# Graph layers on one Trainium2 core: rows split into two float32r parts instead of three bf16 parts, with the count table widened on chip

**Trace summary.** The page is one execution under the profiler, slowest core; times in us unless marked ns, Lnnn a source line. Parts: engine busy times, 40 slices in busy tenths (PEclk is TensorE's granted clock), DMA queues, the critical chain, the costliest instruction groups (busy, mean ns, idle before and its releaser), DMA issues. The chain is left out here.

```text
span 4639.7 us, 67064 instructions
## 1 busy us (share of the span) xinstructions
PE 3615.1 (78%) x23091; PEld 2331.2 (50%) x23091; DVE 3162.5 (68%) x5677; ACT 2725.1 (59%) x4265; POOL 1899.2 (41%) x1883
## 2 busy tenths in 40 slices
PE   5888888899999999999999566565666666666653
PEld 4777777454554445444544344444444444444442
DVE  9999999433333233332322798888888888889886
ACT  3666666322222222222200799999999999999983
POOL 6222000401000000000011677777777777777774
PEclk9888888999999999999999787887877777778875
DMA  4333323788887788888876666666666666666662
GB/s 138 133 133 129 129 122 137 234 245 246 246 251 225 240 250 246 248 254 246 246 226 182 186 198 199 200 196 200 203 197 202 194 203 198 197 200 201 199 184 76
DMA packets 641678, 920.75 MB, mean 198 GB/s; under 512 B 69714, under 2 KB 423239, under 8 KB 641431
## 3 DMA queue, kind: packets, MB, share of 16 engines
q1 hardware_dynamic: 550727, 782.85, 52.4%
q0 software_dynamic: 59936, 119.71, 10.6%
q10 hardware_dynamic: 30768, 15.26, 1.2%
HBM read 674.96 MB, written 242.59 MB: 198 GB/s over the span
## 5 line engine op out<-in xcount | busy, mean ns | idle before, releaser
L1312 POOL DMA_INDIRECT hgat<-x_rows,edge_src x1564 | 1487.7, 951 | 490.0 <-issue 479.3
L953 PE MATMUL bank<-gran,hp 128*128 128x490 bf16 x7056 | 1503.9, 372 | 27.3 <-DVE hp L1098 27.3
L953 PEld LDWEIGHTS bank<-gran,hp 128*128 128x128 bf16 x7056 | 677.2, 96 | 821.3 <-DVE hp L1098 28.8
L815 POOL DMA_INDIRECT x_sb<-h_rows,last_i x147 | 138.8, 944 | 1500.5 <-DMA h_rows<-h_out 1466.0
L1389 PE MATMUL bank<-c_b,one_b 96*128 96x512 bf16 x309 | 136.3, 441 | 727.2 <-DVE prod_e L1427 724.4
L1442 DVE TENSOR_SCALAR bank<-rows_e,edge_same,edge_first 128x128 f32<-128x128 f32 x1564 | 644.7, 412 | 42.5
L611 PEld LDWEIGHTS bank<-hi_hot,lo_hot 128*128 128x128 bf16 x7840 | 544.5, 155 | 219.3 <-issue 70.6
L611 PE MATMUL bank<-hi_hot,lo_hot 128*128 128x49 bf16 x7840 | 572.9, 219 | 95.4 <-DVE hi_hot L403 93.3
L527 ACT CAST stage<-bank 128x490 bf16<-128x490 f32 x784 | 451.1, 575 | 308.9 <-PE bank L611 298.3
L1019 DVE TENSOR_SCALAR t<-bank,c_sb 128x512 f32<-128x512 f32 x82 | 61.6, 751 | 826.9 <-PE bank L928 817.3
L400 DVE TENSOR_TENSOR lo_hot<-lo_t,rep_lo 128x8960 bf16<-128x8960 bf16 x112 | 539.3, 4815 | 0.5 <-PE bank L611 0.4
(11 more groups left out here) (238 smaller groups left out, 4547.8 us busy)
## 6 DMA issues: line engine op xcount, KB each, us to landing
gran<-step_counts SPq DMA_DIRECT2D x336, 857.5 KB, 4.9
dist<-weight_by_step SPq DMA_DIRECT2D x391, 256.0 KB, 4.4
running_products<-rows_e SPq DMA_DIRECT2D x391, 256.0 KB, 3.7
step_counts<-stage SPq DMA_DIRECT2D x112, 857.5 KB
ef<-in_edge_attr SPq DMA_DIRECT2D x391, 224.0 KB, 4.5
hgat<-x_rows,edge_src POOLq DMA_INDIRECT x1564
kn<-keep_and_norm_of_steps SPq DMA_DIRECT2D x48, 490.0 KB, 6.7
edge_filter_times_attr<-g_out SPq DMA_DIRECT2D x82, 256.0 KB, 3.5
```

Source lines behind the costliest of these rows:

```text
L953: last = nc.tensor.matmul(y, hp[:, 7 * g + i, part, :], gran[:, g, :, i * IS:(i + 1) * IS], start=first, stop=last_)
L1312: pool.indirect_dma_start(out=hgat[:, b % U, c, :], out_offset=None, in_=x1_d, in_offset=bass.IndirectOffsetOnAxis(ap=edge_src[:, b, c:c + ...
```

**Old kernel.**

- time, median of 3 runs: 4638.19 us (4637.86 to 4645.36)
- span of the profiled execution: 4639.7 us
- TensorE busy over the span: 3615.1 us (78%)
- VectorE, ScalarE busy over the span: 3162.5 us (68%), 2725.1 us (59%)
- 1500 to 2000 us (layers): TensorE, VectorE, ScalarE busy: 500.0, 165.0, 121.5 us
- same stretch: granted TensorE clock, DMA share, rate: 1.00, 0.81, 247 GB/s
- 2600 to 4639 us (edges): TensorE, VectorE, ScalarE busy: 1226.7, 1780.3, 1837.6 us

**Computes.**

```python
def layernorm(x):
    return (x - mean(x)) / sqrt(var(x) + 1e-5)

# first part: three graph convolutions on x (6250 x 128), 200000 edges sorted by dst
deg_out, deg_in = counts of src and of dst, at least 1
h = x
for W, b, relu in ((W1, b1, True), (W2, b2, True), (W3, b3, False)):
    m = (h @ W)[src] * rsqrt(deg_out)[src][:, None]
    h = segment_sum(m, dst) * rsqrt(deg_in)[:, None] + b
    h = maximum(h, 0) if relu else h
x = layernorm(x + h)

# second part: an edge filter from edge_weight, and a product over the edges of each dst
bf = exp(coeff * (dist[:, None] - centers) ** 2)          # 200000 x 128
bf = ssp(ssp(bf @ V1 + c1) @ V2 + c2)                       # ssp(z) = softplus(z) - ln 2
msg = x[src] * edge_attr * bf * cut(dist)[:, None]
agg = segment_prod(msg, dst)
x = layernorm(x + ssp(agg @ V3 + c3))
```

**Modification.** Node rows are split into two float32r parts instead of three bf16 parts, so a granule has 14 matmuls. Both operands of such a matmul are float32r, so the counts, still stored and loaded as bf16, are widened on chip into two buffers: VectorE converts columns 0 to 279 of each of the 7 groups of 490 (the counts of node tiles 0 to 3), ScalarE columns 280 to 489 (tiles 4 to 6). There is one set of parts instead of two: the parts of the next layer's tiles 0 to 34 are written in the last block, each behind the granule that last used it. The table in memory is laid out so that a granule is one contiguous run of 6860 bytes in each partition (before: 7 runs of 980 bytes), and its store from the first stage is now in 7 runs. Five granule buffers take the place of seven, and the input rows for the residual are loaded in seven pieces.

```diff
-PARTS = 3
+PARTS = 2
 NG7 = 7
+RING = 5
+WIDE = 2
+NEAR = 4
+NEARC = NEAR * IS
...
-    p_d = scratch("step_counts", (ITS, P, IH), BF16)
+    p_d = scratch("step_counts", (NG7, P, ITS, SB), BF16)
...
-                    p_rows = p_d.rearrange("i p c -> p i c")
+                    p_rows = p_d.rearrange("g p i c -> p i g c")
                     for j in range(7):
                         with sp.Fori(4 * j, 4 * j + 4) as i:
                             for u in range(4):
                                 sp.wait_ge(s_ev, i * 28 + (4 + 7 * (u + 1)))
                                 sp.dma_start(p_rows[:, bass.ds(i * 4 + u, 1)],
-                                             stage[:, u % 2].rearrange("p h s -> p (h s)").unsqueeze(1)
+                                             stage[:, u % 2].rearrange("p (g h) s -> p g (h s)", g=NG7).unsqueeze(1)
...
-            hps = [sbt(f"hp{i}", [P, NT, PARTS, D], BF16) for i in range(2)]
-            gran = sbt("gran", [P, NG7, 7, SB], BF16)
+            hps = sbt("hp", [P, NT, PARTS, D], F32R)
+            hps_f = hps[:].bitcast(F32)
+            gran = sbt("gran", [P, RING, 7, SB], BF16)
+            wide = sbt("wide", [P, WIDE, 7, SB], F32R)
+            x_again = sbt("x_again", [P, 2, 7, D])
...
-            p_rows = p_d.rearrange("(b i) p c -> p b i c", i=7)
+            p_rows = p_d.rearrange("g p (b i) c -> g p b i c", i=7)
...
+                    def load_granule(i):
+                        if i < 3 * BLOCKS * NG7:
+                            b, g = i // NG7 % BLOCKS, i % NG7
+                            if i >= RING:
+                                sp.wait_ge(s_wn, i - RING + 1)
+                                sp.wait_ge(s_wf, i - RING + 1)
+                            sp.dma_start(gran[:, i % RING], p_rows[g, :, b]).then_inc(s_gin[i % RING], 16)
...
@block.scalar
+                    def widen(i):
+                        if i < 3 * BLOCKS * NG7:
+                            act.wait_ge(s_gin[i % RING], 16 * (i // RING + 1))
+                            if i >= WIDE:
+                                act.wait_ge(s_gran, i - WIDE + 1)
+                            nc.scalar.copy(wide[:, i % WIDE, :, NEARC:SB], gran[:, i % RING, :, NEARC:SB]).then_inc(s_wf, 1)
+
+                    def part(k, q):
+                        act.wait_ge(s_hm, NG7 * k + q + 1)
+                        if k:
+                            act.wait_ge(s_gran, NG7 * (BLOCKS * k - 1) + q + 1)
+                        nc.scalar.copy(hps[:, 7 * q:7 * q + 7, 0, :], x_sb[:, 7 * q:7 * q + 7, :]).then_inc(s_p1, 1)
...
-                                part(0, g, 0)
-                            elif b == 0 and g in (1, 5):
-                                part(k, 5 if g == 1 else 6, 0)
-                            elif k < 2 and b in PARTS_AT and g == 1:
-                                part(k + 1, PARTS_AT[b], 0)
+                                part(0, g)
+                            elif b == 0 and g in (2, 6):
+                                part(k, 5 if g == 2 else 6)
+                            elif k < 2 and b == BLOCKS - 1 and 1 <= g <= 5:
+                                part(k + 1, g - 1)
                             if n == 0 and g == NG7 - 1:
                                 act.wait_ge(s_cst, 1)
                                 basis_of(At(0))
+                            if n or g:
+                                widen(NG7 * n + g + 1)
                             if n and g < FB:
                                 slot(filter_of(At(n), g))
-                            if n == 0:
-                                part(0, g, 1)
-                            elif b == 0 and g in (2, 6):
-                                part(k, 5 if g == 2 else 6, 1)
-                            elif k < 2 and b in PARTS_AT and g == 2:
-                                part(k + 1, PARTS_AT[b], 1)
                             if n == 3 * BLOCKS - 1 and g == 2:
                                 root(0)
                             if n == 3 * BLOCKS - 1 and g == 6:
...
-                        hp = hps[k % 2]
-                        pe.wait_ge(s_gin[g], n.value(16, 16))
                         if g == 0:
                             pe.wait_ge(s_scan, n.value(1, 1))
-                        y = ybanks[n.parity()][:, 0:SB]
+                        y, r = ybanks[n.parity()][:, 0:SB], (n.parity() + g) % WIDE
+                        pe.wait_ge(s_wn, n.value(7, g + 1))
                         for i in range(7):
+                            if i == NEAR:
+                                pe.wait_ge(s_wf, n.value(7, g + 1))
                             for part in range(PARTS):
                                 first, last_ = (g, i, part) == (0, 0, 0), (g, i, part) == (6, 6, PARTS - 1)
-                                last = nc.tensor.matmul(y, hp[:, 7 * g + i, part, :], gran[:, g, :, i * IS:(i + 1) * IS],
+                                last = nc.tensor.matmul(y, hps[:, 7 * g + i, part, :], wide[:, r, :, i * IS:(i + 1) * IS],
                                                         start=first, stop=last_)
+                            if i == NEAR - 1:
+                                last.then_inc(s_un, 1)
                         last.then_inc(s_gran, 1)
...
-                    def rest_h(k, q, nth):
-                        part = x_sb[:, 7 * q:7 * q + 7, :]
-                        ready, signal = ((s_p1, s_h1), (s_p2, s_hp))[nth]
-                        dve.wait_ge(ready, NG7 * k + q + 1)
-                        into = part if nth == 0 else hps[k % 2][:, 7 * q:7 * q + 7, 2, :]
-                        nc.vector.tensor_tensor(into, part, hps[k % 2][:, 7 * q:7 * q + 7, nth, :], ALU.subtract
-                                                ).then_inc(signal, 1)
+                    def widen(i):
+                        if i < 3 * BLOCKS * NG7:
+                            dve.wait_ge(s_gin[i % RING], 16 * (i // RING + 1))
+                            if i >= WIDE:
+                                dve.wait_ge(s_un, i - WIDE + 1)
+                            nc.vector.tensor_copy(wide[:, i % WIDE, :, 0:NEARC], gran[:, i % RING, :, 0:NEARC]
+                                                  ).then_inc(s_wn, 1)
+
+                    def rest_h(k, q):
+                        dve.wait_ge(s_p1, NG7 * k + q + 1)
+                        nc.vector.tensor_tensor(hps[:, 7 * q:7 * q + 7, 1, :], x_sb[:, 7 * q:7 * q + 7, :],
+                                                hps_f[:, 7 * q:7 * q + 7, 0, :], ALU.subtract).then_inc(s_hp, 1)
 
                     def last_rows():
                         dve.wait_ge(s_pairs, 16 * NT)
@@ -1121,10 +1154,9 @@
 
                     def layer_norm(q):
...
+                    widen(0)
+                    widen(1)
                     for n in range(3 * BLOCKS):
                         k, b = divmod(n, BLOCKS)
                         if n == 0:
                             clear_carry(0)
                             scale_h(0, 0)
+                            for q in range(NG7):
+                                if q + 1 < NG7:
+                                    scale_h(0, q + 1)
+                                rest_h(0, q)
+                                if q:
+                                    widen(q + 1)
+                            first_bias()
                         for g in range(NG7):
-                            if n == 0 and g:
-                                rest_h(0, g - 1, 1)
-                            if b == 0 and n and g == 5:
-                                scale_h(k, 6)
-                            if n and g < FB:
-                                slot(filter_of(At(n), g))
+                            if b == 0 and n and g in (2, 6):
+                                rest_h(k, 5 if g == 2 else 6)
+                            if n:
+                                widen(NG7 * n + g + 1)
                             if g == 0 and n:
                                 post(At(n - 1))
                                 if b == 0:
                                     clear_carry(k)
+                            if n and g < FB:
+                                slot(filter_of(At(n), g))
                             if n == 1 and g == 1:
                                 dve.wait_ge(s_w, 16 * 6)
                             if n and g == 1:
                                 bias_rows((n - 1) // BLOCKS, At(n - 1))
-                            if n == 0:
-                                if g + 1 < NG7:
-                                    scale_h(0, g + 1)
-                                rest_h(0, g, 0)
-                                if g == NG7 - 1:
-                                    rest_h(0, g, 1)
-                                    first_bias()
-                            elif b == 0:
-                                if g == 1:
-                                    scale_h(k, 5)
-                                if g in (2, 3):
```

(56 more changed lines are left out.)

18 lines of the change are left out of this document (9 added, 9 removed).

**After the run.** New time over old: 0.9418, so faster.

The changed kernel takes 4368.96 us (median of 4 runs, 4364.94 to 4374.54) against 4638.52 us before: ratio 0.9418, 95% interval 0.9406 to 0.943, about 5.8% faster. Forecast were 4300 us, 4220 to 4410. First the page of the changed kernel.

The account below looks back on a forecast made before the run. TensorE was taken to bound the layers, near balance with DMA after the change: blocks of 28 instead of 35.3 us, 48 x 7.3 = 350 us off, 10 to 20 back at layer changes, giving 4300 us from 4638.52, range 4220 to 4410.

Parts of the forecast that it names:

- The mechanism: In the layers TensorE bounds; float32r streams as one pass, and 98 instead of 147 count matmuls shorten a 35.3 us block.
- The price of a float32r matmul: Count matmuls in the layers: one pass of 0.213 us each, 98 of them 20.9 us a block.
- The waits of a block: Filter slots sit ahead of widenings in VectorE's and ScalarE's queues, with two wide buffers: 2 to 4 us a block.
- The casts: Widening a granule: ScalarE about 1.55 us for 1470 elements, VectorE 1.1 to 2.3 us for 1960.
- The layer changes: At the two layer changes fewer matmuls hide the last rows' store and gather: 10 to 20 us back.
- The near balance with the DMA: A layer block's 8.1 MB take 26.6 us of DMA at 305 GB/s, beside a block of 27 to 29 us.
- The other side: Float32r count matmuls stream as two passes, 0.427 us: blocks 45.8 us, kernel about 5140 us; chance of slower 0.10.
- 48 blocks x 7.3 us less 15: Layer blocks fall from 35.3 to 28 us, 350 us off; 10 to 20 us come back at the layer changes.

Follow-up runs that it names:

- run 12: No run label: "in one run" (490 streamed columns contiguous) meets "12 blocks". That kernel, the changed one with its wide buffer by node tile, took 4351.86 us.

**Why the prediction was right, and which terms were off.**

**The mechanism was right.** The forecast said that TensorE bounds the layers, that a float32r matmul is one pass, and that two parts instead of three therefore shorten them. Measured: 4368.96 us after 4638.52 us, ratio 0.9418 (0.9406 to 0.943). The main cause is the count matmuls: 4704 instead of 7056, and 1120.1 instead of 1503.9 us of TensorE time, 383.8 us less. Of these, 280.6 us arrived as a shorter layer stage. The rest went back in 75 us of waits for the filter's tile `s` (what VectorE makes of the filter's first matmul, and what its second one multiplies), 25 us of waits for parts and widened granules, and 3 us of other matmuls.

**The price of a float32r matmul was set too low.** The forecast took 0.213 us, a fourth of a float32 matmul of 512 columns. In a full row of them the pitch (from the start of one to the start of the next) is 0.2307 us, that of bf16 ones 0.210. Over 4704 matmuls the 0.0203 us are 95 us: with two bf16 parts and no widening the kernel took 4267.11 us. About 7 of the 20 ns come from the 7 runs into which the 490 streamed columns are cut, some 1.1 ns for each further run: with one run the pitch fell to 0.2239 us and the kernel took 4351.86 us. The rest of the 20 ns lies in the stream and grows with the columns: beyond its columns at 2.4 GHz a matmul with one run takes 18.7 ns at 490 columns and 14.7 at 350 (0.2229 and 0.1605 us, both without the first of the row, which takes longer), so it is not a fixed cost. A bf16 one has 6 ns at 490 columns. Halving the stationary columns changed the pitch by 1 ns. The forecast had no term for any of this, and it is 98 x 0.0177 = 1.7 us of a block. What makes the stream slower stays open. The Trainium skill, page "TensorE: Matmul & The Clock Gate", section "Weight-path perf modes", says that the fast weight load is off for FP32; the trace agrees, 190 ns a load against 96 for bf16, but the load stays under the stream, and its width did not set the pitch.

**The waits of a block were in size right, in cause half right.** The forecast put 2 to 4 us a block for widenings that stand behind the filter's work. A block takes 29.02 us, of which 22.7 are count matmuls, 4.5 other matmuls and 1.83 a wait. But that wait is the reverse: the filter's second matmul waits for VectorE, which the change makes scan the last block first. It was not a cost of the widening: with casts of a seventh of the size the waits for `s` stayed at 76.6 us and an ordinary block at 29.0 us (the kernel took 4364.7 us, one run), and with no casts at all 40 of them still took 74.6 us. With the whole filter slot ahead of the scan, as before the change, the kernel took 4326.15 us; with only its maximum ahead, 4333.59 us. With the maximum ahead, the second slot two granules later and the gathered pairs read later it took 4277.42 us and a block 27.23 us. A granule that takes 3.2 us instead of 4.5 leaves the filter's chain, with the scan and the scaling (1.9 us) in it, too little time between two slots: either the scan leaves the chain or the slots move apart. The forecast looked at neither the order nor that distance.

**The casts were cheap, as hoped at the lower end.** VectorE takes 1326 ns for 1960 elements (forecast 1.1 to 2.3 us; its own row, 1092 ns for 896, scales to 1.2 to 2.4), ScalarE 1419 ns for 1470 (forecast 1550). The Trainium skill, page "VectorE: DVE Perf Modes", section on the perf-mode tier table, gives 1227 ns for a float32 copy of 2048 elements from SBUF, two at a time; the trace lies near it, 13% above that in proportion, with a bf16 source.

**A stall was not foreseen.** VectorE waited in the second block 21.9 us for 49 gathers, and TensorE stood 17.6 us for the widening behind them. With that reading three blocks later the kernel took 4356.84 us. The widening only gives the wait its name. Before the change VectorE waited 25.3 us for the same gathers, which ended at the same 919 us, and TensorE stood 1.5 us; with two bf16 parts and no widening TensorE stood 18.05 us for `s`, which VectorE makes behind the same wait. The gathers did not get faster, and the blocks that covered them got shorter. The layers also start 6.7 us later, since the first casts wait for the first granules ahead of the first parts; with the parts first, 5.1 us came back.

**The layer changes cost less than forecast.** There the last rows are stored and gathered before the next layer's last parts can be made, and the forecast had 10 to 20 us more for it. The two blocks at the changes are 11.7 and 11.8 us longer than an ordinary one and the blocks ahead of them 0.3 and 1.8; before the change it was 9.8 and 9.2 us and nothing ahead. That is 6.6 us more. Only 0.6 us of it is waiting (11.1 us for parts and 4.3 for widened granules, against 14.8); the rest is in slower matmuls, as those behind the new waits: 42 of them take 11.4 us where a row at the full clock needs 9.7.

**The near balance with the DMA was not reached.** The forecast named 26.6 us a block as the DMA's time at 305 GB/s. With contiguous granules the queue moves 353 GB/s at full share, and the share was 0.83. With the table's old layout, 7 runs of 980 bytes in a partition, the share was 0.93 and the time 4376.34 us, a difference of no more than its uncertainty.

The other side, float32r as two passes at 0.427 us, did not happen.

The sum: 48 blocks x 7.3 us less 15 were forecast, about 335 us; 270 us were measured, and 276 between the two profiled executions. The 59 us that are missing there: 40 us in the 37 ordinary blocks with filter work, which take 29.0 us and not 28 (1.8 us more of count matmuls, 0.5 more of others, 1.2 less of waits); 19 in the second block, most of it the stall; 7 in the last block, which became no shorter (4.4 us of it are a wait for a widened granule); 7 for the later start. Against them stand 5 us from five blocks without filter work, which fell from 31.8 to 23.4 us, 6 us at the layer changes and 3 us in the stages behind the layers.

**What to carry to other kernels.**

When work is taken from the bounding engine, look again at every chain that this work used to hide: here a chain through three engines between two slots fitted into 4.5 us and, with the scan in it, not into 3.2, and a changed order in another engine's queue cost 1% of the time. Look also at what ends at a fixed time beside the bounding engine: the gathers ended at 919 us before and after, a wait of 1.5 us for them became one of 17.6, and without any widening it was 18. Read such a result later, where nothing that the bounding engine needs stands behind it in the same queue. A faster data type is priced from a row of matmuls back to back, as the start of the next operation less the start of the row over the count. The row must be whole and of one shape: here one longer first matmul and one wider last one among 48 made a cost that grows with the columns look fixed (0.1640 instead of 0.1605 us). And the stream of the moving operand is best laid out as one run when an operation on chip writes it anyway.

**What the runs showed of the hardware that was not expected.**

- A float32r matmul of 490 columns takes the time of one pass, with a pitch of 0.2239 us when the streamed columns are one run and 0.2307 us when they are seven of 70; bf16 in seven runs 0.2104 us. Without the first of the row the excess over the columns at 2.4 GHz is 18.7 ns at 490 columns and 14.7 at 350 in one run, 18.8 at 350 in five and 25.5 at 490 in seven.
- The first float32r matmul of a row behind the small filter matmuls takes 0.314 us, 84 ns more than the others; the first bf16 one in the same place takes 0.210, no more than the others.
- Behind the same wait of 1.83 us TensorE kept its full clock in some blocks and went to the lower level in others: with the 490 columns in one run 12 blocks took 29.9 us at a mean granted clock of 0.94, and the others 28.3 at 1.00.
- The weight load of a float32r matmul takes 190 ns (bf16: 96), 139 ns with half the columns, and its width did not change the pitch by more than 1 ns at 490 columns: at 350 columns the pitch was 0.1605 us, less than one load's duration of 197 ns, so loads overlap each other or their shown durations have waiting in them.
- VectorE's cast from bf16 to float32r with an output scattered into runs of 280 bytes took as long (1325 ns) as one with runs of 1120 bytes (1326 ns).
- The DMA queue moved 353 GB/s at full share with runs mostly of 6860 bytes and 305 with runs mostly of 980.
